# A macaron mixture-of-experts kernel: in the expert stages ScalarE copies the weights, VectorE empties PSUM, and GpSimd writes zeros to 288 spare columns behind every scatter

## The chip, the cores and the metric

The kernel runs on one core of a Trainium2 chip. The metric is the device time of one execution in microseconds, the median of several runs.

## What is computed

The input is 16 sequences of 512 rows with 128 features, 8192 rows in all. A feed-forward block, an attention block and the same feed-forward block again are each added to it:

```
x = x + 0.5 * ffn(layernorm(x))
x = x + attn(layernorm(x))
x = x + 0.5 * ffn(layernorm(x))

def ffn(x):                                   # 8 experts, 2 per row, D = 128, F = 256
    scores = x @ router                       # rows x 8
    gates  = sigmoid of the two largest scores of a row, 0 elsewhere
    for e in experts:
        xe  = x * gates[e]
        out += (silu(xe @ w_in[e]) * (xe @ w_swiglu[e])) @ w_out[e]
    out += (silu(x @ w_in_shared.T) * (x @ w_swiglu_shared.T)) @ w_out_shared.T
```

The attention has one head over the 512 rows of a sequence; its softmax is taken in four chunks of 128 keys.

## The kernel before

The rows stay in SBUF, 64 groups of 128 rows (`X`). A routing stage goes over 16 blocks of 512 rows: it normalises them, scores them, computes for each row its place in the regions of its two experts, and GpSimd scatters the rows with a gate and a return address to HBM (`pairs`). Then comes an expert stage, `experts(0)`, which this document calls stage 0. An attention stage over the 16 sequences follows; it also routes the rows for the second feed-forward block. Then `experts(1)`, called stage 1, and a last stage that adds the results up and stores the output.

Each engine has a program of its own, written out by hand, and counters (semaphores) order them. There is no scheduler: an engine takes its instructions in the order of the code, and an instruction that waits holds all that stand behind it on its engine.

An expert stage goes over 71 tiles (`NT`) of 256 rows, each for one expert. Per tile:

- SyncE loads the tile from `pairs` into one of 10 slots of `XS` (L906), after the scatters of the tile ten before have landed (`y_sent`).
- ScalarE multiplies its two halves with their gates, `scale` (L914).
- TensorE transposes them into PSUM, `turn` (L981).
- The transposed tile is split into a high part `XSH` in the reduced format (`high`, L927 on ScalarE) and the rest `XSL` (`low`, L852 on VectorE).
- The weights of the tile's expert, 128x1024, are copied from `WE` to one of two `WX` buffers (`weights`, L840 on VectorE). The expert's number comes from a table in SBUF by register reads (class `Numbers`).
- TensorE makes the two up products, 12 matmuls (`up`, L972 to L974); ScalarE takes the silu of one (L942); VectorE multiplies it with the other (`product`, L846); TensorE makes the down product (`down`, L994).
- The result leaves PSUM, times 0.5, into `YO` (`send`, L934 on ScalarE), and GpSimd scatters its two halves to `results` in HBM with two indirect DMAs (L886), whose row numbers lie in `XS`.

The engines run tiles ahead of one another: in the round of tile i, TensorE does `up(i)`, `turn(i+2)` and `down(i-1)`. Stage 1 weaves 12 half blocks of the shared expert into the rounds; these have no scatter, and VectorE adds their result to `X` (`half_add`). The stage behind either expert stage waits for every scatter (`y_sent`) before it loads `results`.

GpSimd's whole program of an expert stage is this:

```
for i in range(NT):
    u = slot(i)
    pool.wait_ge(k["e_out"], done + i + 1)
    for j in range(2):
        pool.indirect_dma_start(results, ..., YO[:, u, j, :], None).then_inc(y_sent[u], 16)
```

Of the kernel before, what the change touches and what calls it, by code (L numbers as in the profile page):

```python
# [10 lines left out]
ACT = mybir.ActivationFunctionType  # L11
ALU = mybir.AluOpType
AXX = mybir.AxisListType.X

P = 128
# [3 lines left out]
ds = bass.ds  # L19
# [20 lines left out]
def macaron(nc, batch, wq, bq, wk, bk, wv, bv, wo, bo, router, w_in_sh, w_out_sh, w_sw_sh,  # L40
            w_in_e, w_sw_e, w_out_e, out):
    B, S, D = batch.shape
    E, _, F = w_in_e.shape
    N = B * S
    T = N // P
    NB = T // BT
# [18 lines left out]
    AB = 3  # L65
    YBUFS = 4
    EARLY = 3
    WOVEN = 6
    LATE = EARLY + WOVEN
    GROUPS = [(0, 1), (1, 4), (4, 8), (8, 12), (12, 16)]  # L70
# [9 lines left out]
    with ExitStack() as ctx:  # L80
        def sb(name, shape, dt=F32, mem=ctx):
            return mem.enter_context(nc.sbuf_tensor(name, shape, dt))

        def sem(name):
            return ctx.enter_context(nc.semaphore(name))

        def sems(name, n):
            return [sem(f"{name}{i}") for i in range(n)]

        bank = [ctx.enter_context(nc.psum_tensor(f"bank{i}", [P, 512], F32)) for i in range(8)]  # L90
# [4 lines left out]
        WE = sb("WE", [P, E * 4 * F], F32R)  # L95
# [15 lines left out]
        dest = sb("dest", [P, TOPK, T], I32)  # L111
        pad_rows = sb("pad_rows", [P, 2 * E, ROW])
        pad_at = sb("pad_at", [1, E], I32)
        eps_c = sb("eps_c", [P, 1])
        ints = sb("ints", [P, E * 2], I32)

# [38 lines left out]
        yf_loaded = sems("yf_loaded", YBUFS)  # L155
        scattered1 = sems("scattered1_", RB)
        scattered2 = sems("scattered2_", AB)
        xs_loaded = sems("xs_loaded", XB)
        y_sent = sems("y_sent", XB)
        stored = sems("stored", 2)  # L160
# [604 lines left out]
        def experts(ffn):  # L765
            done = NT * ffn
            with ExitStack() as own:
                mem = ctx if ffn else own
                XS = sb(f"XS{ffn}", [P, XB, 2, ROW], mem=mem)
                YO = sb(f"YO{ffn}", [P, XB, 2, D], mem=mem)  # L770
# [8 lines left out]
                ALL = NT + halves  # L779
# [9 lines left out]
                def is_half(n):  # L789
                    return tile_at[n] is None  # L790
# [4 lines left out]
                def half_of(n):  # L795
                    return EARLY + half_at.index(n) // 2, half_at.index(n) % 2

                def half_x(n):
                    b, h = half_of(n)
                    return XTR[:, W * b + 2 * P * h:W * b + 2 * P * (h + 1)]  # L800

                def slot(i):
                    return (done + i) % XB

                def turns(i):
                    return (done + i) // XB
# [24 lines left out]

                @block.vector
                def _(dve):
                    dve.wait_ge(k["table_done"], ffn + 1)
                    no = Numbers(dve, "dve")

                    def weights(n):
                        i = tile_at[n]
                        e = no.expert(i)
                        dve.tensor_copy(WX[:, n % 2, :, :].rearrange("p h f -> p (h f)"),  # L840
                                        WE[:, ds(e * 4 * F, 4 * F)]).then_inc(k["e_weights"], 1)

                    def product(n):
                        dve.wait_ge(k["e_silu"], past + n + 1)
                        dve.wait_ge(k["e_up1"], past + n + 1)
                        dve.tensor_tensor(HT[:, n % 2, :], bank[4 + n % 2][:, :], SG[:, n % 2, :], ALU.mult)\  # L846
                           .then_inc(k["e_hid"], 1)

                    def low(n):
                        dve.wait_ge(k["xs_high"], past + n + 1)  # L850
                        x = half_x(n) if is_half(n) else bank[tile_at[n] % 2][:, 0:2 * P]
                        dve.tensor_tensor(XSL[:, n % 2, :], x, XSH[:, n % 2, :].bitcast(F32),  # L852
                                          ALU.subtract).then_inc(k["xs_low"], 1)

                    def half_add(n):
                        b, h = half_of(n)
                        dve.wait_ge(k["e_down"], past + n + 1)
                        half = X[:, BT * b + 2 * h:BT * b + 2 * h + 2, :]
                        dve.scalar_tensor_tensor(out=half, in0=bank[6 + n % 2][:, 0:2 * D].rearrange("p (j d) -> p j d", d=D),
                                                 scalar=0.5, in1=half, op0=ALU.mult, op1=ALU.add)\  # L860
                           .then_inc(k["half_added"], 1)

                    no.ahead(0)
                    dve.wait_ge(xs_loaded[slot(0)], 16 * (turns(0) + 1))
                    weights(0)
                    for i in range(-2, ALL):
                        if 0 <= i:
                            product(i)
                        if i + 3 < ALL and not is_half(i + 3):
                            no.ahead(tile_at[i + 3])  # L870
                        if i + 2 < ALL:
                            low(i + 2)
                            if i + 2 and not is_half(i + 2):
                                weights(i + 2)
                        elif ffn and i == ALL - 2:
                            dve_shared_step(dve, LATE - 2, LATE, NB, KH, KL, None, None)
                        if 0 <= i - 1 and is_half(i - 1):
                            half_add(i - 1)

                @block.gpsimd  # L880
                def _(pool):
# [4 lines that stand above are left out]
                            pool.indirect_dma_start(  # L886
                                results, bass.IndirectOffsetOnAxis(ap=XS[:, u, j, AT_DEST:AT_DEST + 1].bitcast(U32), axis=0),
                                YO[:, u, j, :], None).then_inc(y_sent[u], 16)

                @block.sync  # L890
                def _(sp):
# [17 lines left out]
                @block.scalar  # L909
                def _(act):  # L910
                    def scale(i, j):
                        if j == 0:
                            act.wait_ge(xs_loaded[slot(i)], 16 * (turns(i) + 1))
                        act.activation(XG[:, i % 2, j, :], XS[:, slot(i), j, 0:D], ACT.Copy,  # L914
                                       scale=XS[:, slot(i), j, AT_GATE:AT_GATE + 1]).then_inc(k["xs_scaled"], 1)

                    def high(n):
                        if is_half(n):
                            b, h = half_of(n)
                            act.wait_ge(k["xt_copied"], NB * ffn + b + 1)  # L920
                            if n >= 2:
                                act.wait_ge(k["e_up1"], past + n - 1)
                            act.activation(XSH[:, n % 2, :], half_x(n), ACT.Copy).then_inc(k["xs_high"], 1)
                        else:
                            i = tile_at[n]
                            act.wait_ge(k["xs_turned"], done + i + 1)
                            act.activation(XSH[:, n % 2, :], bank[i % 2][:, 0:2 * P], ACT.Copy).then_inc(k["xs_high"], 1)  # L927

                    def send(n):
                        i = tile_at[n]  # L930
                        act.wait_ge(k["e_down"], past + n + 1)
                        if turns(i):
                            act.wait_ge(y_sent[slot(i)], 32 * turns(i))
                        act.activation(YO[:, slot(i), :, :].rearrange("p j d -> p (j d)"), bank[6 + n % 2][:, 0:2 * D],  # L934
                                       ACT.Copy, scale=0.5).then_inc(k["e_out"], 1)

                    scale(0, 0)
                    scale(0, 1)
                    for i in range(-2, ALL + 1):
                        if 0 <= i < ALL:  # L940
                            act.wait_ge(k["e_up0"], past + i + 1)
                            act.activation(SG[:, i % 2, :], bank[2 + i % 2][:, :], ACT.Silu).then_inc(k["e_silu"], 1)  # L942
                        gated = i + 3 < ALL and not is_half(i + 3)
                        if gated:
                            scale(tile_at[i + 3], 0)
                        if i + 2 < ALL:
                            high(i + 2)
                        elif ffn and i < ALL:
                            act_kept_high(act, LATE + i + 2 - ALL, LATE, KH)
                        if gated:  # L950
                            scale(tile_at[i + 3], 1)
                        if 0 <= i - 1 < ALL and not is_half(i - 1):
                            send(i - 1)

                @block.tensor
                def _(pe):
# [672 lines left out]
```

## Time and profile before

| what | us |
|---|---|
| median of 3 runs | 951.73 (951.34 to 951.86) |
| the profiled execution | 952.11 |
| its span in the trace | 950.4 |
| TensorE busy | 817.8 (86%) |
| GpSimd (POOL) busy | 659.6 (69%) |
| VectorE (DVE) busy | 655.7 (69%) |
| ScalarE (ACT) busy | 573.6 (60%) |
| L886, the results' scatter: 284, busy | 282.9 |
| L840, the weight copy on VectorE: 142, busy | 100.4 |
| L927 and L934, the two PSUM copies on ScalarE: 142 each, busy | 54.7 each |

The profile comes from one execution. The span runs from the first instruction to the last; the time of the execution has 1.7 us around it. A share of busy time is a mean over stages of different kinds, so it doesn't tell which engine sets a stage's end. An instruction's shown duration has some latency at both ends: on ScalarE and VectorE the next one can start before the shown end. Register reads, branches and waits are not counted as busy.

### The profile page before, as it was taken

How to read it: one execution, taken by the hardware profiler on the slowest of the kernel's cores; microseconds unless marked ns; L12 is line 12 of the kernel's file. 1: busy time of each engine (PE TensorE's matmuls, PEld its weight loads, DVE VectorE, ACT ScalarE, POOL GpSimd, SP SyncE). 2: the span in 40 equal slices, each digit the busy share in tenths (PEclk: the TensorE clock that was granted, in tenths of full speed). 3: DMA queues.
4: the chain of work that ended last, by engine and by line, in shares of the span. 5: the costliest groups of instructions: out<-in, count | busy, mean ns of one | idle time of the engine just before them, and what ended most of it. 6: DMA issues, size and time to landing. Idle time of an engine off the chain costs nothing.

```text
span 950.4 us, 19336 instructions
## 1 busy us (share of the span) xinstructions
PE 817.8 (86%) x5737; PEld 720.3 (76%) x5737; DVE 655.7 (69%) x2101; ACT 573.6 (60%) x1668; POOL 659.6 (69%) x734
## 2 busy tenths in 40 slices
PE   4677777739999999379999999996699999999984
PEld 3566666639999999336766767775499999999973
DVE  6786965626666666257999999896566666666565
ACT  3323332127777777289988879873267777676631
POOL 4888888837777777660688887767556677676655
PEclk9997877969999999789999999998799999999998
DMA  9711111432333333260112211111533333233189
GB/s 237 199 49 48 46 49 49 92 80 91 107 104 111 102 105 93 80 174 2 51 60 77 72 45 41 41 43 38 111 89 87 95 88 92 88 95 88 48 240 297
DMA packets 113066, 88.00 MB, mean 93 GB/s; under 512 B 13571, under 2 KB 102278, under 8 KB 112966
## 3 DMA queue, kind: packets, MB, share of 16 engines
q1 hardware_dynamic: 94816, 51.08, 21.3%
q0 software_dynamic: 17280, 35.69, 10.8%
q8 instruction: 50, 0.82, 0.4%
q14 instruction: 50, 0.41, 0.1%
q10 hardware_dynamic: 870, 0.01, 0.1%
HBM read 43.68 MB, written 43.04 MB: 91 GB/s over the span
## 4 chain that ended last, share of the span: by engine, by line
PE 34%; POOL 30%; DVE 17%; issue 10%; DMA 5%; ACT 3%; SPq 1%; POOLq 0%; DVEq 0%; ACTq 0%
POOL results L886 15%; POOL pairs L415 9%; PE bank L994 8%; PE bank L972 4%; PE bank L973 4%; PE bank L974 4%; POOL pairs L1084 3%; DMA YF<-results 2%; PE bank L1436 2%; PE bank L1460 2%; DVE PAY L1172 2%; PE bank L981 2%; POOL PAY L406 2%; DVE NM L1125 2%; DVE PR L1148 1%
## 5 line engine op out<-in xcount | busy, mean ns | idle before, releaser
L886 POOL DMA_INDIRECT results<-YO,XS x284 | 282.9, 996 | 133.8 <-issue 78.7
L846 DVE TENSOR_TENSOR HT<-bank,SG 128x512 f32<-128x512 f32 x154 | 106.5, 691 | 139.8 <-PE bank L974 139.7
L972 PE MATMUL bank<-XSH,WX 128*128 128x256 f32 x568 | 174.0, 306 | 0.0
L1084 POOL DMA_INDIRECT pairs<-PAY,POS x128 | 133.1, 1040 | 58.4 <-issue 28.6
L973 PE MATMUL bank<-XSL,WX 128*128 128x256 f32 x568 | 162.0, 285 | 0.0
L974 PE MATMUL bank<-XSH,WX 128*128 128x256 f32 x568 | 161.8, 285 | 0.0
L415 POOL DMA_INDIRECT pairs<-PAY,POS x128 | 128.0, 1000 | 40.5 <-issue 19.1
L994 PE MATMUL bank<-WOE,HT 128*128 x1136 | 150.2, 275 | 0.1
L994 PEld LDWEIGHTS bank<-WOE,HT 128*128 128x128 f32 x1136 | 138.2, 192 | 0.5 <-issue 0.5
L942 ACT ACTIVATE SG<-bank 128x512 f32<-128x512 f32 x154 | 92.1, 598 | 58.8 <-PE bank L974 58.7
L914 ACT ACTIVATE XG<-XS 128x128 f32<-128x128 f32 x284 | 111.0, 392 | 26.8 <-DMA XS<-pairs 26.7
L840 DVE CAST WX<-WE 128x1024 fp32r x142 | 100.4, 707 | 16.0 <-DMA XS<-pairs 16.0
L973 PEld LDWEIGHTS bank<-XSL,WX 128*128 128x128 f32 x568 | 110.6, 195 | 0.0
L972 PEld LDWEIGHTS bank<-XSH,WX 128*128 128x128 f32 x568 | 110.2, 194 | 0.0
L974 PEld LDWEIGHTS bank<-XSH,WX 128*128 128x128 f32 x568 | 110.0, 194 | 0.0
L1311 ACT ACTIVATE PR<-bank,NM 128x128 f32<-128x128 f32 x256 | 90.9, 383 | 0.5 <-DVE NM L1125 0.5
L465 ACT ACTIVATE SSG<-bank 128x512 f32<-128x512 f32 x32 | 19.1, 596 | 113.4 <-PE bank L647 113.4
L934 ACT ACTIVATE YO<-bank 128x256 f32<-128x256 f32 x142 | 54.7, 385 | 37.5 <-PE bank L994 36.0
L981 PE MATMUL bank<-ident,XG 128*128 128x128 f32 x284 | 55.8, 279 | 20.2 <-ACT XG L914 20.2
L1436 PE MATMUL bank<-KT,QT 128*128 128x512 f32 x128 | 65.7, 596 | 2.6 <-ACT PR L1311 2.3
L1460 PEld LDWEIGHTS bank<-V,PT 128*128 128x128 f32 x512 | 62.0, 192 | 6.7 <-issue 6.7
L1460 PE MATMUL bank<-V,PT 128*128 128x128 f32 x512 | 66.1, 277 | 0.0
(209 smaller groups left out, 1750.2 us busy)
## 6 DMA issues: line engine op xcount, KB each, us to landing
XS<-pairs SPq DMA_DIRECT2D x142, 130.0 KB, 2.2
Y<-results SPq DMA_DIRECT2D x32, 256.0 KB, 3.2
YF<-results SPq DMA_DIRECT2D x32, 256.0 KB, 4.5
results<-YO,XS POOLq DMA_INDIRECT x284, 2.5
pairs<-PAY,POS POOLq DMA_INDIRECT x256, 2.4
out<-X SPq DMA_DIRECT2D x16, 256.0 KB, 4.4
pairs<-pad_rows SPq DMA_DIRECT2D x16, 130.0 KB, 4.6
pairs<-pad_rows SPq DMA_DIRECT2D x1, 1040.0 KB, 15.1
```

The costliest lines, as they stand in the source:

```text
L415: pool.indirect_dma_start(pairs, bass.IndirectOffsetOnAxis(ap=POS[:, b % RB, j, c:c + 1], axis=0), PAY[:, b % RB, c, j, :], None).then_inc ...
L840: dve.tensor_copy(WX[:, n % 2, :, :].rearrange("p h f -> p (h f)"), WE[:, ds(e * 4 * F, 4 * F)]).then_inc(k["e_weights"], 1)
L846: dve.tensor_tensor(HT[:, n % 2, :], bank[4 + n % 2][:, :], SG[:, n % 2, :], ALU.mult)\
L886: pool.indirect_dma_start(results, bass.IndirectOffsetOnAxis(ap=XS[:, u, j, AT_DEST:AT_DEST + 1].bitcast(U32), axis=0), YO[:, u, j, :], No ...
L914: act.activation(XG[:, i % 2, j, :], XS[:, slot(i), j, 0:D], ACT.Copy, scale=XS[:, slot(i), j, AT_GATE:AT_GATE + 1]).then_inc(k["xs_scaled ...
L942: act.activation(SG[:, i % 2, :], bank[2 + i % 2][:, :], ACT.Silu).then_inc(k["e_silu"], 1)
L972: pe.matmul(ps, wl[:, w], hi, start=True, stop=False)
L973: pe.matmul(ps, wh[:, w], lo, start=False, stop=False)
L974: mm = pe.matmul(ps, wh[:, w], hi, start=False, stop=True)
L994: mm = pe.matmul(chunk(bank[6 + n % 2], j), HT[:, n % 2, (2 * c + j) * P:(2 * c + j + 1) * P], w, start=(c == 0), stop=(c == FC - 1))
L1084: pool.indirect_dma_start(pairs, bass.IndirectOffsetOnAxis(ap=POS[:, b % AB, j, c:c + 1], axis=0), PAY[:, b % AB, c, j, :], None).then_inc ...
L1460: mm = pe.matmul(chunk(bank[2], a), PT[:, a % 2, g * P:(g + 1) * P], V[:, b % 2, g, :], start=False, stop=(a == BT - 1 and g == G - 1))
```

## The change

ScalarE gives `high` and `send` to VectorE and takes `weights`, with the register reads that find the expert. On ScalarE `weights` waits for the up products of the tile two back, which read the same `WX` buffer, and `scale` now waits for the transpose of the tile two back. VectorE's round becomes `product`, `high`, `low`, `send`. GpSimd writes zeros to a new buffer `SPARE`, 128 x 288, behind each of the 284 scatters, and each writing waits for the one before it; nothing reads `SPARE`.

```diff
+    SPARE_W = 9 * P // 4
...
+        SPARE = sb("SPARE", [P, SPARE_W])
...
+        spare_set = sem("spare_set")
...
                 @block.vector
                 def _(dve):
-                    dve.wait_ge(k["table_done"], ffn + 1)
-                    no = Numbers(dve, "dve")
-
-                    def weights(n):
-                        i = tile_at[n]
-                        e = no.expert(i)
-                        dve.tensor_copy(WX[:, n % 2, :, :].rearrange("p h f -> p (h f)"),
-                                        WE[:, ds(e * 4 * F, 4 * F)]).then_inc(k["e_weights"], 1)
-
...
+                    def high(n):
+                        if is_half(n):
+                            b, h = half_of(n)
+                            dve.wait_ge(k["xt_copied"], NB * ffn + b + 1)
+                            dve.tensor_copy(XSH[:, n % 2, :], half_x(n)).then_inc(k["xs_high"], 1)
+                        else:
+                            i = tile_at[n]
+                            dve.wait_ge(k["xs_turned"], done + i + 1)
+                            dve.tensor_copy(XSH[:, n % 2, :], bank[i % 2][:, 0:2 * P]).then_inc(k["xs_high"], 1)
+
+                    def send(n):
+                        i = tile_at[n]
+                        dve.wait_ge(k["e_down"], past + n + 1)
+                        if turns(i):
+                            dve.wait_ge(y_sent[slot(i)], 32 * turns(i))
+                        dve.tensor_scalar(YO[:, slot(i), :, :].rearrange("p j d -> p (j d)"), bank[6 + n % 2][:, 0:2 * D],
+                                          0.5, None, ALU.mult).then_inc(k["e_out"], 1)
...
-                    no.ahead(0)
-                    dve.wait_ge(xs_loaded[slot(0)], 16 * (turns(0) + 1))
-                    weights(0)
-                    for i in range(-2, ALL):
-                        if 0 <= i:
+                    for i in range(-2, ALL + 1):
+                        if 0 <= i < ALL:
                             product(i)
-                        if i + 3 < ALL and not is_half(i + 3):
-                            no.ahead(tile_at[i + 3])
                         if i + 2 < ALL:
+                            high(i + 2)
                             low(i + 2)
-                            if i + 2 and not is_half(i + 2):
-                                weights(i + 2)
...
+                        elif 0 <= i - 1:
+                            send(i - 1)
 
                 @block.gpsimd
                 def _(pool):
...
+                            writes = 2 * (done + i) + j
+                            if writes:
+                                pool.wait_ge(spare_set, writes)
+                            pool.memset(SPARE[:, :], 0.0).then_inc(spare_set, 1)
...
                     def scale(i, j):
                         if j == 0:
                             act.wait_ge(xs_loaded[slot(i)], 16 * (turns(i) + 1))
+                            if i >= 2:
+                                act.wait_ge(k["xs_turned"], done + i - 1)
...
+                    def weights(n):
+                        e = no.expert(tile_at[n])
+                        if n >= 2:
+                            act.wait_ge(k["e_up1"], past + n - 1)
+                        act.activation(WX[:, n % 2, :, :].rearrange("p h f -> p (h f)"), WE[:, ds(e * 4 * F, 4 * F)], ACT.Copy)\
+                           .then_inc(k["e_weights"], 1)
...
                         gated = i + 3 < ALL and not is_half(i + 3)
                         if gated:
                             scale(tile_at[i + 3], 0)
-                        if i + 2 < ALL:
-                            high(i + 2)
-                        elif ffn and i < ALL:
+                        if i + 2 < ALL and not is_half(i + 2):
+                            weights(i + 2)
+                        elif ffn and i + 2 >= ALL:
                             act_kept_high(act, LATE + i + 2 - ALL, LATE, KH)
                         if gated:
+                            no.ahead(tile_at[i + 3])
                             scale(tile_at[i + 3], 1)
-                        if 0 <= i - 1 < ALL and not is_half(i - 1):
-                            send(i - 1)
```

How the instructions stand on two engines. GpSimd, from the start of stage 0 (`YO` the outputs, `XS` the row numbers), before:

```order
L880 UNCONDITIONAL_BRANCH
L886 DMA results<-YO,XS 20480x128 [waits e_out]
L886 DMA results<-YO,XS 20480x128
L886 DMA results<-YO,XS 20480x128 [waits e_out]
L886 DMA results<-YO,XS 20480x128
```

and with the change:

```order
L888 UNCONDITIONAL_BRANCH
L894 DMA results<-YO,XS 20480x128 [waits e_out]
L900 MEMSET SPARE 128x288
L894 DMA results<-YO,XS 20480x128
L900 MEMSET SPARE 128x288 [waits spare_set]
L894 DMA results<-YO,XS 20480x128 [waits e_out]
L900 MEMSET SPARE 128x288 [waits spare_set]
```

A memset stands behind each scatter; the scatter behind it doesn't wait for it, the next memset does.

VectorE, one round in the middle of stage 0 (`HT` the product, `XSH` and `XSL` the two parts, `WX` the weights, `YO` the output), before:

```order
L846 TENSOR_TENSOR HT<-bank,SG 128x512 [waits e_up1,e_silu]
L821 REGISTER_ALU
L822 REGISTER_ALU
L852 TENSOR_TENSOR XSL<-bank,XSH 128x256 [waits xs_high]
L830 ISA
L840 COPY WX<-WE 128x1024
```

and with the change:

```order
L840 TENSOR_TENSOR HT<-bank,SG 128x512 [waits e_up1,e_silu]
L851 CAST XSH<-bank 128x256 [waits xs_turned]
L864 TENSOR_TENSOR XSL<-bank,XSH 128x256 [waits xs_high]
L858 TENSOR_SCALAR YO<-bank 128x256 [waits e_down]
L840 TENSOR_TENSOR HT<-bank,SG 128x512 [waits e_up1,e_silu]
```

The weight copy and its register instructions have gone to ScalarE; the high part and the output have come, each with its wait, and the output is the last of the round.

## Rows read from the trace of the kernel before

**Rows 1.** The chain that ended last, shares of the span by line.
```profile
POOL results L886 15%; POOL pairs L415 9%; PE bank L994 8%; PE bank L972 4%; PE bank L973 4%; PE bank L974 4%; POOL pairs L1084 3%; DMA YF<-results 2%; PE bank L1436 2%; PE bank L1460 2%; DVE PAY L1172 2%; PE bank L981 2%; POOL PAY L406 2%; DVE NM L1125 2%; DVE PR L1148 1%
```
**Rows 2.** Windows: PE, PEld, DVE, ACT, POOL busy us (instructions), granted clock, DMA share, GB/s.
```profile
213.00:395.00 182.00, 176.40 (x1522) 176.03 (x1521) 110.61 (x204) 133.76 (x340) 137.91 (x142) 0.99 0.33 97
695.00:905.00 210.00, 209.84 (x1787) 208.23 (x1786) 134.03 (x247) 146.76 (x369) 145.01 (x142) 1.00 0.29 84
500.00:550.00 50.00, 47.18 (x287) 33.90 (x286) 47.88 (x180) 41.69 (x161) 40.87 (x43) 1.00 0.23 72
```
**Rows 3.** Timeline of GpSimd, stage 0: start us, duration us, instruction, idle before, releaser.
```profile
213.67 0.97 POOL L886 DMA_INDIRECT results<-YO,XS  x1 [13.61 <-ACT YO L934]
...
337.54 0.97 POOL L886 DMA_INDIRECT results<-YO,XS  x1 [0.30 <-issue]
338.81 0.97 POOL L886 DMA_INDIRECT results<-YO,XS  x1 [0.30 <-issue]
...
393.58 0.97 POOL L886 DMA_INDIRECT results<-YO,XS  x1 [0.31 <-issue]
```
**Rows 4.** GpSimd's waits in stage 0 (213 to 395 us): total, times, longest.
```profile
POOL results L886 <- issue: 43.0, 141, 0.3
```
**Rows 5.** Timeline of TensorE, stage 0: first up matmul of two successive tiles.
```profile
337.51 0.36 PE L972 MATMUL bank<-XSH,WX 128*128 128x256 f32 x1
...
340.06 0.36 PE L972 MATMUL bank<-XSH,WX 128*128 128x256 f32 x1
```
**Rows 6.** Line L886 in stage 1 (695 to 905 us): ns min/median/max; idle before, times.
```profile
L886 POOL DMA_INDIRECT results<-YO,XS x142: 955/962/1470, 695.7 to 903.6; - x142
...
  ACT YO L934: 41.5, 25
```
**Rows 7.** Timeline of GpSimd, stage 1: its first and its last scatter.
```profile
695.73 0.96 POOL L886 DMA_INDIRECT results<-YO,XS  x1 [12.99 <-ACT YO L934]
...
903.59 1.36 POOL L886 DMA_INDIRECT results<-YO,XS  x1 [0.30 <-issue]
```
**Rows 8.** Timeline of GpSimd, the start: memsets of other widths.
```profile
0.82 0.20 POOL L370 MEMSET ident<- 128x128 f32 x1 [0.29 <-POOLq L1618]
0.96 0.20 POOL L370 MEMSET before<- 128x128 bf16 x1
...
3.10 1.83 POOL L388 MEMSET pad_rows<- 128x2080 f32 x1
```
**Rows 9.** Timeline of GpSimd, attention stage: an addition between two scatters.
```profile
472.87 0.96 POOL L1084 DMA_INDIRECT pairs<-PAY,POS  x1 [0.30 <-issue]
473.86 1.27 POOL L1060 TENSOR_TENSOR Y<-Y 128x512 f32<-128x512 f32 x1
475.29 0.98 POOL L1084 DMA_INDIRECT pairs<-PAY,POS  x1 [0.17 <-issue]
```
**Rows 10.** Timeline of VectorE and ScalarE, one round of stage 0.
```profile
334.20 0.69 DVE L846 TENSOR_TENSOR HT<-bank,SG 128x512 f32<-128x512 f32 x1 [0.92 <-PE bank L974]
...
335.25 0.39 ACT L934 ACTIVATE YO<-bank 128x256 f32<-128x256 f32 x1 [0.22 <-PE bank L994]
```
**Rows 11.** Copies of other shapes, each by its line: ns min/median/max.
```profile
L553 DVE COPY WT<-bank x1: 415/415/415, 18.7 to 18.7; 128x256 f32<-128x256 f32 x1
...
L1345 ACT ACTIVATE KHa<-XTR x3: 613/615/616, 640.3 to 641.4; 128x512 fp32r<-128x512 f32 x3
...
L489 ACT ACTIVATE WE<-stage x1: 3616/3616/3616, 92.9 to 92.9; 128x4096 fp32r<-128x4096 f32 x1
```
**Rows 12.** DMA issues: KB each, median us from issue to landing.
```profile
XS<-pairs SPq DMA_DIRECT2D x142, 130.0 KB, 2.2
...
results<-YO,XS POOLq DMA_INDIRECT x284, 2.5
```
**Rows 13.** Timeline of VectorE and GpSimd, stage 1: a scatter under a weight copy.
```profile
704.94 0.68 DVE L840 CAST WX<-WE 128x1024 fp32r x1
...
705.10 1.35 POOL L886 DMA_INDIRECT results<-YO,XS  x1 [0.30 <-issue]
```

More of the change, by code:

```diff
@@ L913, in scale @@
                             act.wait_ge(xs_loaded[slot(i)], 16 * (turns(i) + 1))
+                            if i >= 2:
+                                act.wait_ge(k["xs_turned"], done + i - 1)
                         act.activation(XG[:, i % 2, j, :], XS[:, slot(i), j, 0:D], ACT.Copy,
                                        scale=XS[:, slot(i), j, AT_GATE:AT_GATE + 1]).then_inc(k["xs_scaled"], 1)
[L917 to L935, printed above, removed]
+                    act.wait_ge(k["table_done"], ffn + 1)
+                    no = Numbers(act, "act")
+                    def weights(n):
[4 more added lines that the diff above has]
+                           .then_inc(k["e_weights"], 1)
+                    no.ahead(0)
                     scale(0, 0)
                     scale(0, 1)
-                    for i in range(-2, ALL + 1):
+                    for i in range(-2, ALL):
                         if 0 <= i < ALL:
```

## The prediction

> **What bounds the kernel now.** I read the chain of waits first, to find the stages that the change touches and who sets their end. L886, GpSimd's scatter of the experts' results, holds 15% of the chain, more than any other line; the matmuls of the expert stages, L972 to L974 and L994, hold about 20% [rows 1]. So both engines are on the chain, and it has to be told apart by stage.
>
> Then the windows. In both expert stages (213 to 395 us and 695 to 905 us) TensorE is busy almost throughout at a granted clock of 0.99 to 1.00, VectorE 61 to 64% and ScalarE 70 to 74% [rows 2]. So VectorE and ScalarE have room, and a copy moved from one to the other is not by itself on the path.
>
> Then GpSimd's timeline. In stage 0 the scatters follow one another without a break from 213.67 to 393.58: 141 intervals in 179.91 us, 1.276 us each, of which 0.97 is the scatter and 0.30 a gap [rows 3]. The waits of that stretch say that 141 of the 142 gaps are "issue", with no producer behind them, and only the first waits for an output [rows 4]. A tile has two scatters, 2.552 us; TensorE's own round from one tile's first up matmul to the next is 340.06 - 337.51 = 2.55 us [rows 5]. **In stage 0 both engines run full, side by side**, and whatever is put on GpSimd lengthens the stage at once. Stage 1 has the same 71 tiles and 12 half blocks of the shared expert, which use TensorE but not GpSimd. There GpSimd waits 41.5 us for outputs, in 25 places; 13.0 of them precede its first scatter [rows 6, 7]. It has some 28 us of room, no more.
>
> **The price of one zeroing.** No memset stands behind a scatter in this trace. The same instruction at other widths does: 128 columns took 0.20 us and 2080 took 1.83 [rows 8], so 0.000835 us a column, and 288 columns take 0.20 + 160 x 0.000835 = 0.334 us. What an inserted instruction does to the gap is to be seen in the attention stage, where an addition that the next scatter doesn't wait for lies between two scatters: it starts 0.03 us after the first (it has a wait of its own, already met, as the memset has), and the next scatter of 0.98 us follows 0.16 to 0.17 us behind its end [rows 9]. So the gap of 0.30 is partly filled, not doubled. The interval becomes 0.98 + 0.03 + 0.334 + 0.165 = 1.51 us; I take 1.505, between the two readings of the last gap. Bounds: nothing at all, if the memset fits into the 0.30 us that now stand empty; and 0.98 + 0.03 + 0.334 + 0.30 = 1.644, if the scatter keeps its whole gap. I take the value between, because rows 9 show the same order of instructions. A gain below nothing is excluded: GpSimd loses no instruction.
>
> **Stage 0.** 141 intervals x (1.505 - 1.276) = 32.3 us. The first output also comes later. Before, VectorE's product starts at 334.20 and ScalarE's output copy of the same round ends at 335.25 + 0.39 = 335.64 [rows 10]. Now VectorE does product, high part, low part and output in a row: 0.69 + 3 x 0.415 = 1.94 us (0.415 is VectorE's copy of 128x256 out of PSUM [rows 11]), so it ends at 336.14, 0.5 us later. That shifts the start of the scatters once: **stage 0 +32.8 us.**
>
> GpSimd must not starve for this sum. It falls 3.01 - 2.55 = 0.46 us behind per tile, and XS has 10 slots. An output of tile i needs the load of tile i+3 (its transpose stands ahead of the down matmuls on TensorE), and that load waits for the scatters of tile i-7. From those to the output: landing 2.5 and load 2.2 [rows 12], then less than one round of TensorE and VectorE's four operations, 2.55 + 1.94: some 9 us. Six tiles of scatters, 18 us, lie in between. So SP's queue and then TensorE will be held back after some 20 tiles, by 0.46 us a tile, and GpSimd never.
>
> **Stage 1.** GpSimd's first scatter started at 695.73, its last started at 903.59 and ended at 904.95 [rows 7]: 207.9 us for 71 tiles, waits and all, 2.93 us a tile. Two scatters now cost 3.01 without any wait, so the slack is used up and GpSimd is the bound here too. Now: 695.73 + 0.5 + 141 x 1.505 + 0.97 = 909.4: **+4.4 us.** What follows both stages (the landing, the loads of the results, the sums) hangs on the last scatter and moves with it.
>
> **Copies that change engine: nothing.** The weight copy of 128x1024 costs VectorE 0.68 us [rows 13]. ScalarE takes 0.615 for 512 columns and 3.616 for 4096 [rows 11], so 0.615 + 512 x 0.000837 = 1.04 us; the bounds are 0.68 and 1.23. ScalarE's busy time in stage 0 is 133.76 / 71 = 1.88 us a tile [rows 2]; less two copies of 0.39, plus 1.04, it is 2.14. VectorE: 110.61 / 71 = 1.56, less 0.68, plus 0.83, makes 1.71. Both lie under GpSimd's 3.01, and would under TensorE's 2.55. The added wait of the weight copy (for the up matmuls of tile i) has the second half of the scaling and the next silu behind it on ScalarE; those matmuls end at about the time the first scaling does, and the WX written is used two rounds later. The wait of the scaling for the transpose of two tiles back is long met. The register reads that go with the weights move with them; nothing shows them on VectorE, where the next product follows on time.
>
> **The lock between VectorE and GpSimd.** The scatter at 705.10 began under VectorE's weight copy and took 1.35 us [rows 13]. In stage 1 a scatter takes 145.01 / 142 = 1.021 us in the mean and 0.962 in the median [rows 2, 6]; in stage 0 the mean is 0.971. So the copies cost some 8.4 us of GpSimd's time in stage 1, where it has slack. My sum has none of that, as the weight copies leave VectorE and the copies that come read PSUM. The Trainium skill, SBUF — State Buffer, "SBUF: two separate sides" and "Who interferes with whom", says that a plain fp32 copy within SBUF on VectorE locks GpSimd out of the port that it needs for descriptors, and an operation with at most one SBUF input outside the two-port modes doesn't. By that rule the 8.4 us vanish with the change; rows 13 agree with it.
>
> **Sum.** +32.8 + 4.4 = +37.2 us. The profiled execution took 952.11 us (span 950.4), 0.4 above the median of 951.73; the same addition on the median gives **988.9 us, forecast 989.** The interval carries nearly all of it: 0.03 us more or less on it is 4.2 us in stage 0 and up to 4.2 in stage 1, so this case spans 981 to 998.
>
> **Rivals.**
> 1. *The zeroing is cheaper.* Two memsets of 128 columns start 0.14 us apart though each is shown 0.20 long [rows 8]: 0.06 overlap. If the next scatter likewise starts before the memset's shown end, the interval is 1.445: stage 0 +23.8 + 0.5, and stage 1, at 2.89 us a tile bound by TensorE again, the 0.5 and four longer intervals behind the last outputs, 4 x 0.17, +1.2: 977. Against it: behind the addition the gap is there [rows 9]. The Trainium skill, GPSIMD Engine Reference, "2.1 Instruction dispatch", says that consecutive Pool instructions are no barrier: each core goes on to the next one when its own share is done. By that rule this rival would be the case. Chance 0.12.
> 2. *Not slower.* The 0.30 us ahead of a scatter is preparation that can run while the memset does. By starts, a memset of 288 columns occupies 0.14 + 160 x 0.000835 = 0.27 us. If that lies wholly inside the 0.30, the interval stays at 1.276 and only the 0.5 us at the start is left, 952.2. It decides at 0.30 us of memset. Against it: the addition left 0.16 us of the gap standing [rows 9]. Chance 0.03.
> 3. *The gap stays whole.* Interval 1.644: stage 0 141 x 0.368 + 0.5 = +52.4, stage 1 695.73 + 0.5 + 141 x 1.644 + 0.97 = 929.0, +24.0: 1028. Chance 0.07.
> 4. *The long scatters stay*, because something other than the weight copy makes them: stage 1 another 8.4 us, 997. Chance 0.04.
> 5. *TensorE's clock falls.* Held back 0.46 us a tile in stage 0, it might drop from 2.4 to 1.2 GHz, and a tile of 2.55 us would take 5.1, above GpSimd's 3.01; over half the stage that is 35 x 2.1 = +73, 1062. Against it: at 500 to 550 us the weight loads fill 33.9 of 50 us and the clock is 1.00 [rows 2]; here they would fill about 84%. Chance 0.03.
>
> **How the numbers follow.** The forecast has 0.70; the rest, 0.01, is for something faster that I can't name. The range goes down past rival 1 to 975 and up past rival 4, with an interval of 1.54, to 1004; rivals 2, 3 and 5, 0.13, and a tail of the forecast lie outside. A measurement here can tell 0.2%, 1.9 us, from no change. Only rival 2 lies within that (0.03); faster 0.01; slower 0.96.
>
> **What would show it.** In the profile after: in stage 0 scatters of 0.96 to 0.98 us every 1.505 us, between them a memset of 0.33 us with a gap of 0.16 behind it, and no wait for an output past the first; the stage 33 us longer; TensorE idle about 0.4 us a tile in its later part; stage 1's last scatter ending about 4 us later; no scatter above 1.1 us in the expert stages; ScalarE's weight copy at 1.04 us. It is wrong if the memset doesn't lengthen the interval by 0.2 us or more, if GpSimd waits for outputs in stage 0 past its first tile, or if TensorE's clock there is below 0.95.

## The result, and the profile after

The changed kernel takes 987.1 us in the median (985.05 to 987.67), against 953.26 for the kernel before in the same comparisons: a ratio of 1.0354, with a 95% interval from 1.0342 to 1.0367, or about +34 us. The forecast was +37.2 us. Medians and ratios here and below leave out two disturbed runs, one of w144 (1361.95 us) and one of the kernel before (2023.13 us). The profiled execution has a span of 984.8 us, 34.4 more than before.

Here is where the 34.4 us lie, by the first load of `XS`, the first load of `Y` behind stage 0, and the end of the last scatter of stage 1, each read from the timelines of SyncE and GpSimd:

| stretch | before | after | difference | forecast |
|---|---|---|---|---|
| routing, to the first `XS` load | 201.62 | 201.29 | -0.3 | 0 |
| stage 0, to the first `Y` load | 194.20 | 225.74 | **+31.5** | +32.8 |
| attention, to the first `XS` load | 288.57 | 288.12 | -0.5 | 0 |
| stage 1, to the last scatter's end | 220.56 | 222.52 | **+2.0** | +4.4 |
| last stage | 45.45 | 47.13 | +1.7 | 0 |

GpSimd's timeline after, at the start, in the middle and at the end of stage 0, and at both ends of stage 1 (it answers [rows 3, 7]):

```profile
214.06 0.97 POOL L894 DMA_INDIRECT results<-YO,XS  x1 [14.31 <-DVE YO L858]
215.03 0.36 POOL L900 MEMSET SPARE<- 128x288 f32 x1
215.55 0.98 POOL L894 DMA_INDIRECT results<-YO,XS  x1 [0.17 <-issue]
...
336.61 0.98 POOL L894 DMA_INDIRECT results<-YO,XS  x1 [0.17 <-issue]
337.58 0.35 POOL L900 MEMSET SPARE<- 128x288 f32 x1
338.10 0.98 POOL L894 DMA_INDIRECT results<-YO,XS  x1 [0.16 <-issue]
...
424.77 0.98 POOL L894 DMA_INDIRECT results<-YO,XS  x1 [0.17 <-issue]
...
727.23 0.96 POOL L894 DMA_INDIRECT results<-YO,XS  x1 [13.79 <-DVE YO L858]
...
936.70 0.97 POOL L894 DMA_INDIRECT results<-YO,XS  x1 [0.17 <-issue]
```

The memset follows its scatter at once, and the next scatter follows 0.16 to 0.17 us behind the memset. From 214.06 to 424.77 that makes 141 intervals of 1.494 us (forecast 1.505, before 1.276); in stage 1, from 727.23 to 936.70, 1.486. Those 141 intervals of stage 1 took 207.86 us before, when GpSimd waited for outputs, and take 209.47 now, when it doesn't. So the same instructions cost 31 us in one stage and 2 in the other.

Who waits, first GpSimd in stage 0, then TensorE there (213 to 425 us; total, times, longest):

```profile
POOL results L894 <- issue: 22.5, 137, 0.2
POOL results L894 <- DVE YO L858: 15.0, 5, 14.3
...
PE bank L985 <- ACT XG L928: 10.1, 11, 2.3
```

GpSimd stood still for an output only at the start (14.3 of 15.0 us); the other four waits are the usual gap of 0.17 us. TensorE, which before never waited in this stretch, now waits for scaled tiles, that is for loads that SyncE holds back until slots come free (it waited 61 times for scatters to land). The distance between an output and its scatter shows the backlog, here for tile 24:

```profile
274.54 0.41 DVE L858 TENSOR_SCALAR YO<-bank 128x256 f32<-128x256 f32 x1
...
285.79 0.98 POOL L894 DMA_INDIRECT results<-YO,XS  x1 [0.17 <-DVE YO L858]
```

The output was ready at 274.95, and its scatter began 10.84 us later. The distance grew by about 0.44 us a tile up to there and then stayed between 8.1 and 11.5 us, the last tile (13.3) aside.

The granted clock of TensorE, in windows as in [rows 2], with one transpose from its timeline:

```profile
260.00:300.00 40.00, 37.03 (x312) 36.02 (x312) 24.88 (x56) 30.38 (x57) 35.55 (x54) 1.00 0.32 89
...
386.00:388.00 2.00, 2.00 (x12) 2.00 (x11) 1.47 (x4) 1.10 (x2) 1.83 (x3) 0.50 0.45 132
...
385.14 0.69 PE L985 MATMUL bank<-ident,XG 128*128 128x128 f32 x2 [2.04 <-ACT XG L928]
```

Held back, TensorE kept 2.4 GHz (1.00) nearly throughout. After one wait of 2.04 us it ran at 1.2 GHz for 3.4 us; after the longest, of 2.27 us, it stayed at 2.4. GpSimd's timeline has no mark of it, since the backlog covers it.

### The profile page after: what moved, and what is told of

It is laid out like the page before. It is cut to its first block, busy times and chain, and to the rows that moved or that the text cites. A ratio compares the mean times of both kernels' runs of the same rounds, so it can differ in the third digit from the quotient of the medians.

```text
span 984.8 us, 19884 instructions
## 1 busy us (share of the span) xinstructions
PE 829.9 (84%) x5737; PEld 724.9 (74%) x5737; DVE 681.7 (69%) x2255; ACT 601.3 (61%) x1514; POOL 751.5 (76%) x1018
## 4 chain that ended last, share of the span: by engine, by line
POOL 54%; PE 14%; DVE 13%; issue 11%; DMA 5%; ACT 3%; SPq 1%; POOLq 0%; ACTq 0%; DVEq 0%
POOL results L894 25%; POOL pairs L418 13%; POOL SPARE L900 9%; POOL pairs L1088 3%; POOL PAY L409 2%; PE bank L1440 2%; PE bank L1464 2%; DVE PAY L1176 2%; DMA YF<-results 2%; DVE NM L1129 2%; DVE PR L1152 1%; PE bank L998 1%; PE bank L1450 1%; DMA XS<-pairs 1%; PE bank L976 1%
## 5 line engine op out<-in xcount | busy, mean ns | idle before, releaser
L894 POOL DMA_INDIRECT results<-YO,XS x284 | 275.9, 971 | 74.5 <-issue 45.7
L998 PE MATMUL bank<-WOE,HT 128*128 x1136 | 153.7, 278 | 0.1
L938 ACT ACTIVATE WX<-WE 128x1024 fp32r x142 | 149.8, 1055 | 4.0 <-PE bank L978 4.0
L900 POOL MEMSET SPARE<- 128x288 f32 x284 | 101.1, 356 | 0.2
L851 DVE CAST XSH<-bank 128x256 fp32r<-128x256 f32 x142 | 58.8, 414 | 20.9 <-PE bank L985 20.9
## 6 DMA issues: line engine op xcount, KB each, us to landing
pairs<-pad_rows SPq DMA_DIRECT2D x1, 1040.0 KB, 15.2
```

The lines of the kernel that those rows point to most:

```text
L894: pool.indirect_dma_start(results, bass.IndirectOffsetOnAxis(ap=XS[:, u, j, AT_DEST:AT_DEST + 1].bitcast(U32), axis=0), YO[:, u, j, :], No ...
L900: pool.memset(SPARE[:, :], 0.0).then_inc(spare_set, 1)
L938: act.activation(WX[:, n % 2, :, :].rearrange("p h f -> p (h f)"), WE[:, ds(e * 4 * F, 4 * F)], ACT.Copy)\
L998: mm = pe.matmul(chunk(bank[6 + n % 2], j), HT[:, n % 2, (2 * c + j) * P:(2 * c + j + 1) * P], w, start=(c == 0), stop=(c == FC - 1))
```

## Experiments

The theory going in: GpSimd's interval alone carries the change; the exchange of the copies is free. The rivals: the exchange costs or gains by itself; the lock between VectorE and GpSimd counts; the gap ahead of a scatter is not what I took it for. Each ratio is against the kernel before, on the same chip. The columns "stage 0" and "stage 1" are measured as in the table above.

| kernel | median us | ratio, 95% interval | interval in stage 0 | stage 0 | stage 1 |
|---|---|---|---|---|---|
| before | 951.7 to 953.3 | 1 | 1.276 | 194.2 | 220.6 |
| the change | 987.1 | 1.0354 (1.0342 to 1.0367) | 1.494 | 225.7 | 222.5 |
| swap_only | 951.6 | 0.9993 (0.9982 to 1.0004) | 1.274 | 194.7 | 221.2 |
| zero_only | 1032.95 | 1.0851 (1.0827 to 1.0874) | 1.662 | 248.6 | 244.9 |
| zero_weights | 988.6 | 1.0374 (1.0353 to 1.0396) | 1.492 | 226.3 | 225.1 |
| zero_psum | 1034.3 | 1.0861 (1.0835 to 1.0888) | 1.667 | 250.2 | 247.3 |
| zero_max | 1035.2 | 1.0870 (1.0856 to 1.0884) | 1.685 | 252.1 | 246.5 |
| zero_reduce | 984.0 | 1.0334 (1.0314 to 1.0353) | 1.492 | 224.8 | 223.0 |
| w1 | 953.9 | 1.0014 (1.0004 to 1.0025) | 1.274 | 194.8 | 221.0 |
| w16 | 955.2 | 1.0027 (1.0013 to 1.0040) | 1.280 | 195.3 | 221.2 |
| w144 | 966.5 | 1.0147 (1.0123 to 1.0172) | 1.372 | 208.3 | 220.9 |
| two_halves | 996.4 | 1.0460 (1.0444 to 1.0475) | 1.532 | 230.7 | 228.8 |
| buffer_only | 953.0 | 1.0011 (1.0001 to 1.0021) | 1.274 | 194.7 | 221.6 |

### The two parts of the change, each alone

swap_only is the change without the zeroing:

```diff
                                 YO[:, u, j, :], None).then_inc(y_sent[u], 16)
-                            writes = 2 * (done + i) + j
-                            if writes:
-                                pool.wait_ge(spare_set, writes)
-                            pool.memset(SPARE[:, :], 0.0).then_inc(spare_set, 1)
```

> The change without the zeroing: ScalarE copies the weights, VectorE takes the high part and the output, GpSimd only scatters. My theory (GpSimd's interval alone carries the change): interval in stage 0 back at 1.276 us, the first output 0.4 us later in each expert stage, no scatter above 1.1 us in stage 1 (42 of 142 are above 1.0 before). Time 0 to +1 us against the kernel before. Rival A, the exchange itself costs time (ScalarE's copy of 1.06 us or VectorE's later output delays TensorE): +3 us or more, TensorE waiting for weights. Rival B, the lock was worth something on the path: -1 us or less.

Measured: no difference, and 2 scatters above 1.1 us in stage 1 (16 before). By itself the exchange is free, and the lock that it removes was worth nothing on the path: both as the theory has it.

zero_only is the kernel before with the zeroing:

```diff
                                 YO[:, u, j, :], None).then_inc(y_sent[u], 16)
+                            writes = 2 * (done + i) + j
+                            if writes:
+                                pool.wait_ge(spare_set, writes)
+                            pool.memset(SPARE[:, :], 0.0).then_inc(spare_set, 1)
```

> The kernel before plus the zeroing behind every scatter; weights stay on VectorE, the PSUM copies on ScalarE. My theory: stage 0 +31 us as in the change (interval 1.494). In stage 1 GpSimd is the bound, and VectorE's weight copies can now stretch its scatters: as they cost a scatter 0.06 us in the mean before, up to 8 us more than the change, so 987 to 996 against 953. Rival, the lock plays no part once GpSimd has a memset between scatters: the same time as the change within 1 us, no scatter above 1.1 us.

Measured: 1032.95 us, about 80 more than before and 46 more than the change, far outside what either theory gave. The parts don't add up: -0 and +80 make +34. The timeline of VectorE and GpSimd in stage 0 of zero_only shows why:

```profile
332.41 0.79 DVE L843 CAST WX<-WE 128x1024 fp32r x1
332.71 0.76 POOL L895 MEMSET SPARE<- 128x288 f32 x1
...
334.94 0.68 DVE L843 CAST WX<-WE 128x1024 fp32r x1
335.13 1.33 POOL L889 DMA_INDIRECT results<-YO,XS  x1 [0.17 <-issue]
```

Here a memset that starts while VectorE copies weights takes 0.76 in place of 0.35, and a scatter that does so 1.33 in place of 0.97. All 62 scatters that start under a copy are stretched, and 68 of 84 memsets; the other 16 start within 0.06 us of the copy's start. In the mean a memset takes 0.456 us here and a scatter 1.034, and the interval rises to 1.66. In the kernel before, both engines ran in step in stage 0, at 2.55 us a tile, and no scatter there began under a copy:

```profile
332.44 0.97 POOL L886 DMA_INDIRECT results<-YO,XS  x1 [0.30 <-issue]
332.60 0.68 DVE L840 CAST WX<-WE 128x1024 fp32r x1
...
334.99 0.97 POOL L886 DMA_INDIRECT results<-YO,XS  x1 [0.30 <-issue]
335.14 0.68 DVE L840 CAST WX<-WE 128x1024 fp32r x1
```

With the zeroing they drift through it, and GpSimd has no slack left to hide what they lose.

### Which half of the exchange protects GpSimd

zero_weights has the zeroing and moves the weight copy alone to ScalarE (added there behind `high`):

```diff
                             high(i + 2)
+                            if not is_half(i + 2):
+                                weights(i + 2)
```

> The zeroing and half of the exchange: the weights go to ScalarE, but the high part and the output stay there too. Theory (only the weight copy's leaving VectorE matters, and GpSimd's 2.99 us a tile still covers ScalarE): no stretched scatter or memset, interval 1.49, 985 to 993 us. Rival (the PSUM copies had to go as well): ScalarE has 1.88 + 1.06 = 2.94 us a tile by shown durations and its waits come on top, GpSimd waits for outputs, 1000 us or more.

zero_psum has the zeroing and moves the two PSUM copies alone to VectorE:

```diff
                         if i + 2 < ALL:
+                            high(i + 2)
                             low(i + 2)
                             if i + 2 and not is_half(i + 2):
                                 weights(i + 2)
...
+                        elif 0 <= i - 1:
+                            send(i - 1)
```

> The zeroing and the other half of the exchange: the high part and the output go to VectorE, the weights stay there too. Theory: the weight copies still stretch memsets and scatters, interval 1.6 to 1.7 us, 1020 to 1040 us. Rival (the order of ScalarE's row mattered, not the lock): 985 to 1000 us.

Measured: 988.6 and 1034.3 us. The weight copy's leaving VectorE is worth the 46 us. Moving the PSUM copies as well makes no clear difference: the intervals of zero_weights and of the change overlap. In zero_weights, too, GpSimd stands still for an output only at the start of each stage (15.2 and 16.0 us). In its profile stage 1 is 2.6 us longer than in the change, about half of it from a later first output and the rest from four scatters above 1.1 us.

### What in the weight copy disturbs GpSimd

Two more kernels keep the weights on VectorE, with the zeroing, and change only the operation. zero_max:

```diff
-                        dve.tensor_copy(WX[:, n % 2, :, :].rearrange("p h f -> p (h f)"),
-                                        WE[:, ds(e * 4 * F, 4 * F)]).then_inc(k["e_weights"], 1)
+                        we = WE[:, ds(e * 4 * F, 4 * F)]
+                        dve.tensor_tensor(WX[:, n % 2, :, :].rearrange("p h f -> p (h f)"),
+                                          we, we, ALU.max).then_inc(k["e_weights"], 1)
```

> As zero_only (the kernel before plus the zeroing, 1033 us), but VectorE's weight copy is written as the maximum of the weights with themselves, a two-input operation, in place of a copy. Theory (the port lock of VectorE's fast copy is what cost zero_only its 46 us over the change): the copy takes about 1.15 us in place of 0.7 to 0.8, no memset and no scatter is stretched, the interval is 1.49 us in both stages and the time 985 to 992 us. Rival (any weight copy on VectorE, or ScalarE's full row, disturbs GpSimd or TensorE): 1015 us or more, with stretched memsets or GpSimd waiting for outputs.

This fell: 1035.2 us, though no memset is longer than 0.37 us. The scatters are, up to 2.03 us, 83 of 284 above 1.1. GpSimd and VectorE in stage 0:

```profile
330.73 0.36 POOL L896 MEMSET SPARE<- 128x288 f32 x1
330.87 1.22 DVE L844 TENSOR_TENSOR WX<-WE 128x1024 fp32r x1
331.25 1.68 POOL L890 DMA_INDIRECT results<-YO,XS  x1 [0.17 <-issue]
...
332.93 0.35 POOL L896 MEMSET SPARE<- 128x288 f32 x1
```

The scatter of 331.25 starts under the maximum and ends 0.84 us after it (332.09), as if it had hardly begun before. So do all 80 scatters above 1.1 us that start under a maximum, and all 62 that start under a copy in zero_only: each ends 0.83 to 0.85 us after that operation. So the fast copy is not the only form that stretches scatters. The operation that is left to compare has one SBUF input. zero_reduce:

```diff
-                        dve.tensor_tensor(WX[:, n % 2, :, :].rearrange("p h f -> p (h f)"),
-                                          we, we, ALU.max).then_inc(k["e_weights"], 1)
+                        dve.tensor_reduce(WX[:, n % 2, :, :].rearrange("p h f -> p (h f)"),
+                                          we.unsqueeze(2), AXX, ALU.max).then_inc(k["e_weights"], 1)
```

> As zero_only and zero_max (zeroing, weight copy on VectorE: 1033 and 1035 us), but VectorE copies the weights by a maximum over an axis of length one, an operation with a single SBUF input that runs at one element a step. Theory (what stretches GpSimd's instructions is VectorE reading SBUF over both its ports, as the fast copy and the two-input maximum do): the copy takes 1.1 to 1.3 us, memsets stay at 0.36, no scatter above 1.1 us, interval 1.49, time 985 to 993 us. Rival (any long weight copy on VectorE, or the rows of VectorE and ScalarE as such): 1015 us or more.

Measured: 984.0 us. VectorE and GpSimd, stage 0:

```profile
330.66 1.21 DVE L844 TENSOR_REDUCE WX<-WE 128x1024 fp32r x1
331.07 0.98 POOL L890 DMA_INDIRECT results<-YO,XS  x1 [0.17 <-issue]
...
332.04 0.36 POOL L896 MEMSET SPARE<- 128x288 f32 x1
```

The same place, the same 1.21 us on VectorE, and the scatter that starts under it takes 0.98. With a weight copy of this form the exchange isn't needed at all. Nor is it the time on VectorE that stretches a scatter: the 118 that start under the reduction take at most 0.98. It isn't two inputs as such either, since `product` takes one of its two from PSUM, and the 36 scatters that start under it in stage 0 of this kernel take at most 0.98. Another operation with both inputs in SBUF does stretch them. In stage 1 of this same kernel the only two scatters above 1.1 us start under the subtraction that makes `KLf`:

```profile
925.90 0.68 DVE L753 TENSOR_TENSOR KLf<-XTR,KHf 128x512 fp32r<-128x512 f32 x1
925.99 1.42 POOL L890 DMA_INDIRECT results<-YO,XS  x1 [0.16 <-issue]
```

So the theory holds in a wider form: memsets and scatters are stretched by the fast copy within SBUF, and scatters alone also by an operation with both inputs in SBUF. Through which port this happens no run here shows. The Trainium skill, SBUF — State Buffer, "Who interferes with whom", says that an operation of VectorE with two SBUF inputs holds up a GpSimd instruction that reads SBUF and not one that only writes it; the rows agree if a scatter counts as reading (it takes its row numbers from `XS`), with memsets of at most 0.37 and scatters of up to 2.03 in zero_max.

### What a memset costs between two scatters

Three kernels change the width of `SPARE` and nothing else:

```diff
-    SPARE_W = 9 * P // 4
+    SPARE_W = 144        # w144; 16 in w16, 1 in w1
```

> The change with 144 columns in place of 288. My theory: memset 0.354 - 144 x 0.000835 = 0.234 us, interval 1.374 us, stage 0 +13.8 + 0.4 us, stage 1 bound by TensorE (2.75 us a tile against 2.93) and +1 us: about +15 to +16 us. Rival, a cost per instruction in place of one per column: as with 288, +34 us.

> The change with 16 spare columns in place of 288. By the rows, a memset takes 0.09 us for one column and 0.13 for 48, and the gap behind a memset is 0.167. My theory (a memset replaces the 0.30 gap by its own time plus 0.167): interval 0.975 + 0.10 + 0.167 = 1.24 us, shorter than the 1.276 without any memset, TensorE sets stage 0 with GpSimd waiting for outputs, time 0 to +1 us against before. Rival A, every memset adds to the 0.30: interval 1.38, stage 0 +14 us. Rival B, a short memset is hidden in the 0.30: interval 1.276, time as before.

> The change with 1 spare column in place of 288. A memset of one column took 0.09 us at the start of the program. If a gap of 0.167 to 0.18 behind any memset is all there is, the interval is 0.97 + 0.09 + 0.17 = 1.23 us, GpSimd is faster than without a memset and waits for outputs in stage 0. If the 0.30 us ahead of a scatter is a fixed time from the scatter before, in which a short memset is hidden, the interval stays at 1.276 to 1.28 as with 16 columns and no memset. Time 952 to 955 us in both cases, as TensorE sets stage 0 then.

Measured: w144 about as expected (1.372 us, +14 us). For the narrow ones my theory missed: with 1 and 16 columns the interval is 1.274 and 1.280, that of no memset at all, and not 1.23 or 1.24. GpSimd in stage 0 of w16, then of w1:

```profile
330.07 0.14 POOL L900 MEMSET SPARE<- 128x16 f32 x1
330.38 0.97 POOL L894 DMA_INDIRECT results<-YO,XS  x1 [0.18 <-issue]
```

```profile
330.99 0.11 POOL L900 MEMSET SPARE<- 128x1 f32 x1
331.30 0.97 POOL L894 DMA_INDIRECT results<-YO,XS  x1 [0.20 <-issue]
```

The gap behind the memset grows as the memset shrinks: 0.14 + 0.18 and 0.11 + 0.20 are both about 0.31. So two limits hold, and the later one counts: 0.30 us from the end of the last scatter, and 0.165 from the end of whatever lies between. Up to about 0.13 us (some 20 columns) are free; beyond that each column costs (0.354 - 0.233) / 144 = 0.00084 us. Both times lie a little above that of swap_only, which has the same intervals; why is open (below).

two_halves splits the zeroing:

```diff
-                            pool.memset(SPARE[:, :], 0.0).then_inc(spare_set, 1)
+                            pool.memset(SPARE[:, 0:P + 16], 0.0).then_inc(spare_set, 1)
+                            pool.memset(SPARE[:, P + 16:SPARE_W], 0.0).then_inc(spare_set, 1)
```

(the wait ahead of them counts two for each round.)

> The change with the 288 columns zeroed by two memsets of 144, the second without a wait. Each takes 0.233 us by itself. Theory one (shown durations add up): interval 0.975 + 2 x 0.233 + 0.167 = 1.61 us, stage 0 +47 us against before, stage 1 +19 us: about 1020 us. Theory two (each core goes on when its share is done, so the second starts some 0.06 us before the first's shown end, as two memsets did at the start of the program): interval 1.55 us, +38.6 and +10.7 us: about 1003 us.

GpSimd in stage 0:

```profile
331.02 0.23 POOL L900 MEMSET SPARE<- 128x144 f32 x1
331.18 0.23 POOL L901 MEMSET SPARE<- 128x144 f32 x1
331.58 0.97 POOL L894 DMA_INDIRECT results<-YO,XS  x1 [0.17 <-issue]
```

The second memset starts 0.16 us after the first, though that is shown 0.23 long, and the interval is 1.532: theory two, and a little less than it gave. But the scatter comes 0.17 us behind the shown end, here as everywhere. The overlap exists between memsets and not between a memset and a scatter.

### The last stage

> The exchange of the copies without the zeroing, but with the buffer of 288 columns in its place in SBUF, zeroed once at the start. It is to tell why the last stage (from the last scatter to the end) took 46.2 to 47.6 us in the four kernels with zeroing and 45.0 to 45.5 in the two without. If it is the shifted place of the later buffers: 46 to 47.5 us here, time +1 to +2.5 us against before. If it is the zeroing or chance: 45 to 45.5 us, time within 1 us of before.

The edit, on swap_only (with the buffer's declarations):

```diff
                 st = Steps(pool, pool_s)
+                pool.memset(SPARE[:, :], 0.0).then_inc(spare_set, 1)
```

Measured: 46.1 us from the last scatter to the end, time 1.0011. That looked like the buffer's place; but zero_reduce and zero_psum have the buffer too and show 45.0 and 44.9, w1 and w16 47.8 and 47.6. GpSimd waits for loads of `results` there 15 or 16 times, 19.0 us in total before and 21.2 with the change. Whether the 1 to 3 us belong to the place of the buffers or to chance in single profiles stays open.

## Why the prediction was right, and where not

**The bound, and stage 0: right.** GpSimd had no slack there, every zeroing lengthened the interval, and TensorE became the one that waits. Of the interval's terms, three were off by a little and nearly cancelled: the memset took 0.354 us and not 0.334, there was no 0.03 ahead of it, and the scatter took 0.977 us; 1.494 in place of 1.505, and 31.5 us in place of 32.8.

**Stage 1: mis-sized.** GpSimd did become the bound there, but the step gave +4.4 us and the trace shows +2.0. The interval was 1.486 us, with scatters of 0.967: 141 x 0.019 = 2.7 us below the sum. In that stage the forecast was a small difference of two numbers above 200, so an error of 1% in the interval halves it. The last stage gave back 1.7 us that no step had.

**Copies that change engine, and the lock: the price was wrong.** I costed the exchange at nothing, which swap_only confirms, and the lock at 8.4 us if it stayed (rival 4, 997 us). zero_only and zero_psum show that it would have cost 46. I took the stretch of the scatters as it was before, in a kernel where stage 0 ran in step and nothing met; I left out that the memsets would be stretched too, and that the drift would bring both under the copy. The sum came out because the change removes that cost, not because the cost was priced rightly. So the net is two parts: zeroing alone +80, and the exchange, free without the zeroing, -46 with it.

**Rival 1** carried the overlap of two memsets over to a scatter. two_halves shows the overlap between memsets, as the rule of the Trainium skill in GPSIMD Engine Reference, "2.1 Instruction dispatch", has it; at 0.17 us behind the shown end, the scatter doesn't go by it. **Rival 2** was right that a memset can be hidden and wrong in its point: up to about 0.13 us, not 0.30. **Rival 3** is excluded by the gap of 0.17 us behind the memset in the change itself and by w144, and **rival 5** happened in one place, for 3.4 us at 1.2 GHz, and cost nothing. The upper end of the range doesn't follow from what it names: an interval of 1.54 alone gives 999 us, and with rival 4's 8.4 us 1007, not 1004.

**The back-pressure: right.** GpSimd did not starve, and the backlog stopped growing at about tile 24 (forecast: some 20). TensorE's idle time did not come as 0.46 us in every tile; its matmuls stood still 11 times, for up to 2.3 us.

## What to carry to other kernels

An instruction added to an engine costs what that stage has left of it: the same 142 memsets cost 31 us where GpSimd was already full, and 2 where it had been waiting. Price an interference not by what the old trace shows but by what it would cost once the victim is the bound: a conflict that hides in slack, or in two engines that happen to run in step, comes out at full price when something shifts their phase. And where VectorE must copy within SBUF beside a busy GpSimd, the form of the operation counts: here the slower one-input form (1.21 us in place of 0.7 to 0.8) made the kernel 49 us faster than the fast copy.

## What the runs showed of the hardware

- A scatter that starts under a VectorE operation with both inputs in SBUF, and not within 0.03 us of its start, ends at the earliest 0.83 us after that operation: up to 2.03 us in place of 0.97, while memsets stay at 0.37 or less. Under the fast weight copy within SBUF both are stretched (scatters to 1.47 us, memsets to 0.89). Under a reduction with one SBUF input, and under a product with one input in PSUM, neither is.
- Ahead of a scatter there are 0.30 us after a scatter and 0.165 after another instruction; a memset of one column (0.11 us) between them changes nothing.
- TensorE waited up to 2.3 us at a time in stage 0 and its clock fell once while it had tiles, behind a wait of 2.04 us, to half for 3.4 us; behind a wait of 2.27 us it did not fall.
